# Attention of a fused layer: the eight query blocks of a kv head in rising order of length

## The edit

The list of blocks becomes 0 to 7 in order. Nothing else in the source changes; what is derived from the list (the length of the unit at each place, TensorE's order, the other engines' orders, the order of the loads of x) follows it.

```diff
-ORDER = [TB - 1 - j // 2 if j % 2 else j // 2 for j in range(TB)]
+ORDER = list(range(TB))
```

## The computation

```python
xn = layernorm(x)
q = rope(xn @ Wq.T)                                  # 32 heads of 128
c_kv = xn @ Wdk.T
k = join(rope(xn @ Wkr.T), c_kv @ Wupk.T); v = c_kv @ Wupv.T   # 8 kv heads
p = softmax(where(causal, (q @ k.T) / sqrt(128), -1e9))
out = x + (p @ v) @ Wo.T + (silu(xn @ W_gate.T) * (xn @ W_up.T)) @ W_down.T
```

## Baseline

| what | before |
| --- | --- |
| median time, three runs | 2536.4 us |
| the profiled execution: its time, its span | 2536.75 us, 2534.2 us |
| PE busy | 2425.0 us (96%) |
| VectorE (DVE) busy | 1538.5 us (61%) |
| ScalarE (ACT) busy | 1180.4 us (47%) |
| GpSimd (POOL) busy | 798.9 us (32%) |
| granted TensorE clock, mean | 0.989 |
| T, 576 key blocks: PE busy | 339.6 us |
| PV, 576 key blocks: PE busy | 515.5 us |

### Its profile

One profiled execution on the slowest core, in us unless ns is written; L12 is line 12 of the kernel. 1 busy time (PEld: TensorE's weight loads), 2 busy tenths in 40 slices (PEclk: granted clock), 3 DMA queues, 4 the chain that ended last, 5 costly groups with the idle time before them and its releaser, 6 DMA issues.

```text
span 2534.2 us, 41298 instructions
## 1 busy us (share of the span) xinstructions
PE 2425.0 (96%) x12352; PEld 2008.1 (79%) x12352; DVE 1538.5 (61%) x3993; ACT 1180.4 (47%) x2317; POOL 798.9 (32%) x815
## 2 busy tenths in 40 slices
PE   6999999996899999999999999999999999999999
PEld 5777778775788888878888888788888888888887
DVE  4333232322667677767676776677677767776775
ACT  2433424242444555545454554445455545545544
POOL 1000000000434444434343443434434434344442
PEclk9999999997999999999999999999999999999999
DMA  6536173444211101010101121211101010101000
GB/s 198 161 112 168 56 198 106 124 143 181 96 34 34 39 31 51 34 51 18 51 18 51 34 101 55 81 34 34 51 18 51 34 51 18 51 18 51 1 10 25
DMA packets 93871, 169.22 MB, mean 67 GB/s; under 512 B 6368, under 2 KB 56032, under 8 KB 87904
## 3 DMA queue, kind: packets, MB, share of 16 engines
q1 hardware_dynamic: 91552, 162.55, 20.3%
q10 hardware_dynamic: 2112, 4.19, 0.5%
HBM read 116.39 MB, written 50.33 MB: 66 GB/s over the span
## 4 chain that ended last, share of the span: by engine, by line
PE 71%; issue 3%; DVE 1%; ACT 0%; POOL 0%; DMA 0%; DVEq 0%; SPq 0%; ACTq 0%; POOLq 0%
PE ob L1037 15%; PE scores L1016 15%; PE misc L996 14%; PE misc L1048 14%; PE ptb L1026 10%; PE misc L1003 2%; DVE wo L971 0%; DVE qT L940 0%; DMA wq_raw<-in_wq 0%; DVE oT L949 0%; POOL prob L854 0%; ACT wo L906 0%; DVE nmax L923 0%; DVE q_cos L934 0%; DVE prob L923 0%
## 5 line engine op out<-in xcount | busy, mean ns | idle before, releaser
L854 POOL TENSOR_TENSOR prob<-prob,rinv 128x512 f32<-128x512 f32 (+7 forms) x512 | 579.6, 1148 | 677.0 <-DVE rinv L963 675.5
L882 ACT ACTIVATE prob<-prob,nmax 128x512 f32<-128x512 f32 (+7 forms) x512 | 397.2, 776 | 370.8 <-DVE nmax L923 360.4
L891 ACT ACTIVATE pT<-ptb 128x512 fp32r<-128x512 f32 x576 | 335.3, 594 | 424.1 <-PE ptb L1026 412.6
L1037 PE MATMUL ob<-pT,v_sb 128*128 128x512 f32 x1728 | 515.5, 416 | 0.0
L1016 PE MATMUL scores<-kT,qT 128*128 128x512 f32 (+3 forms) x2304 | 481.9, 349 | 1.2 <-DVE nmax L923 0.7
L945 DVE TENSOR_TENSOR pT<-ptb,pT 128x512 fp32r<-128x512 f32 x576 | 393.5, 686 | 100.8 <-ACT pT L891 94.5
L1016 PEld LDWEIGHTS scores<-kT,qT 128*128 128x128 f32 x2304 | 380.5, 189 | 55.6 <-issue 2.7
L923 DVE CUSTOM_DVE_ANT_0 prob<-scores,mask 128x512 f32<-128x512 f32 (+7 forms) x512 | 381.0, 752 | 38.2 <-issue 35.8
L996 PE MATMUL misc<-wq,xT 128*128 128x512 f32 x1536 | 384.3, 400 | 18.7 <-DVE wq L967 17.1
L1048 PE MATMUL misc<-wo,oT 128*128 128x512 f32 x1536 | 375.3, 393 | 27.6 <-issue 15.0
L996 PEld LDWEIGHTS misc<-wq,xT 128*128 128x128 f32 x1536 | 287.9, 191 | 84.1 <-issue 20.9
(11 more groups left out here) (74 smaller groups left out, 2115.5 us busy)
## 6 DMA issues: line engine op xcount, KB each, us to landing
ff_raw<-in_ffw SPq DMA_DIRECT2D x56, 384.0 KB, 3.0
k_parts<-stage SPq DMA_DIRECT2D x128, 128.0 KB, 2.4
v_parts<-stage SPq DMA_DIRECT2D x64, 256.0 KB, 3.5
wq_raw<-in_wq SPq DMA_DIRECT2D x16, 1024.0 KB, 5.0
kT<-k_parts SPq DMA_DIRECT2D x16, 1024.0 KB, 6.5
v_sb<-v_parts SPq DMA_DIRECT2D x16, 1024.0 KB, 6.5
wo_raw<-in_wo SPq DMA_DIRECT2D x16, 1024.0 KB, 5.0
xT_parts<-xT SPq DMA_DIRECT2D x16, 512.0 KB, 7.2
```

What stands on the lines that cost most here:

```text
L854: nc.gpsimd.tensor_tensor(prob[:, n % 2, h, 0:W], prob[:, n % 2, h, 0:W], rinv[:, hd % 8:hd % 8 + 1].broadcast_to([P, W]), ALU.mult)\
L882: nc.scalar.activation(prob[:, n % 2, j, 0:W], prob[:, n % 2, j, 0:W], ACT.Exp, bias=nmax[:, hd % 8:hd % 8 + 1], scale=-1.0, accum_out=rsu ...
L891: nc.scalar.activation(pT[:, t % 4, HI], ptb[t % 2][:], ACT.Copy).then_inc(pT_hi, 1)
L1037: mm = nc.tensor.matmul(ob[:], v_sb[:, e % 2, x, j], pT[:, t % 4, y], start=(j == 0 and (x, y) == (HI, HI)), stop=(j == i and x == LO))
```

## Timing with the edit

The edit cost 5.9% of the run time.

The kernel became slower: 2686.43 us, the median of four runs (2684.59 to 2688.89), against 2535.6 us (2534.0 to 2538.39) for the kernel before on the same chip. The ratio is 1.0594, 95% interval 1.0576 to 1.0613. The profiled execution of after took 2687.19 us, with a span of 2685.4 us.

The account below looks back on a forecast made before the run. TensorE, busy 96% of the span, was taken to bound the attention; 3.5 us of new waits per kv head, times 16, gave 56 us, less 12 us given back: net 44 us (1.7%), so 2580 us, range 2556 to 2602 us.

Parts of the forecast that it names:

- The uncovered rotation: Query projection to its turning: 2.3 us wait at a head's third unit; with bank and later wait, 56 us in all.
- the time moves only by its waits: TensorE in the attention: block order changes none of its products, so only waits change the time, net 44 us slower.
- What was to be given back: Output projection's waits for oT (12.4 us) and turnings' waits for normalised scores (7.5 us) may shrink, counted as 12 us.
- The way to the other side: Rotation answered sooner in short steps, oT and normalised-score waits gone: about 2518 us; chance of faster 0.09.

## Looking back

### Why the time came out above the prediction

The measured outcome is a kernel 151 us slower (2686.4 against 2535.6 us). Its main cause: TensorE executes in order, and its list hides each handover to VectorE and GpSimd behind products of neighbouring units. With the units rising, the first three of a kv head are short together, too little is left to hide behind, and TensorE's waits grow by 103 us, 54.5 us of them for the rotated queries. The gaps lower TensorE's clock on top: with two gaps of each kv head filled with products of no use, the kernel was 26.6 us faster. That the hiding counts, and not the place of the units alone, was shown both ways: with the query projection moved forward in the rising order the kernel took 2596.0 us, and with the units left in the old order and the projection moved back 2685.9 us.

The prediction was a loss of 44 us, so 107 us were missing: some 50 us in products that took longer, 26 us in waits that it left out, 22 us in what it counted as given back, and 11 us in the waits that it foresaw (together 110 us, as the terms are read from different stretches).

- **The uncovered rotation was foreseen, and nearly its size.** The prediction gave 2.3 us of waiting at the third unit of a head, 0.7 us for the PSUM bank that output projection and query projection share, and 0.5 us two units on, 56 us in all. The trace after has 2.4, 0.78 and 0.91 us, and the lists of waits 54.5 and 12.6 us more than before, 67 us.
- **The step that failed is "the time moves only by its waits".** That the order changes none of the products was right in number, not in time: the same 12352 products kept TensorE busy 50.3 us longer in the stretch of the attention. Some 30 us of that is the clock: behind a gap of 1.86 us the granted clock was 0.64 while an output projection ran, which took 4.4 us instead of 3.0 us, and with the gaps filled the clock of the stretch was 1.00, the projection back at 3.0 us, and TensorE busy for 30.4 us less without the filling products. The sum had no term for this.
- **What was to be given back came out with the wrong sign.** The prediction counted 12 us back from the output projection's wait for oT, the attention output that VectorE splits (12.4 us), and the turnings' wait for normalised scores (7.5 us). The second wait went, the first grew to 28.2 us (and the same wait in the rows without a releaser from 15.0 to 16.8 us). In the timeline the output projection of a head's first unit waits 1.8 to 4.4 us; ahead of oT, ready at 1299.85 us, VectorE still splits weights (1298.04 us) and reduces scores (1298.69 us). At the start of a loop body, where a wait of 3.75 us was looked at, VectorE also sat idle for 1.8 us with no releaser in the trace; what held it wasn't settled.
- **Bank waits in the other direction were left out.** In the odd step behind a head's first unit the output projection follows the query projection with two heads of scores of two key blocks between, 0.87 us, and waits 0.80 us for VectorE to read the bank: 13.9 us in all. Waits of the scores at the start of a loop body (5.9 us, cause not shown) and of the turnings of the normalised scores for the emptying of their bank (6.6 us more) weren't foreseen either.
- **About 20 us of the longer busy time stay open.** With the gaps filled and the mean clock at 1.00, TensorE was still busy 19.9 us longer than before. That a product behind a gap can't begin before the one ahead has ended (an overlap of some 0.2 us in an unbroken run) isn't shown to be the reason. In the old order with the projection moved back, TensorE waited for the rotation 62 times more than before, but was busy only 31.7 us longer, and the lower clock alone accounts for about that: by the mean clocks of the spans (0.978 of 2686.5 us against 0.989 of 2534.2 us) some 62 us more were spent at half the clock, which is 31 us, an estimate.
- **The way to the other side** (a rotation answered sooner in short steps) didn't occur: the query projection ended at 1308.16 us, and the turning began 3.07 us later, as slow as before. Its time, about 2518 us, comes out as 2516.5 us from its own terms (2536.4 less 12.4 and 7.5 us).

By the mean clocks of the spans (0.976 of 2685.4 us after, 0.988 of 2659.2 us with the gaps filled), filling the gaps took away about 65 us at 1.2 GHz. The Trainium skill's page "TensorE: Matmul & The Clock Gate" (Terms) puts the price of throttled time at that time times the missing share of the clock, which gives 33 us here, an estimate; the 30 us of busy time that the filled gaps gave back agree with it.

### What to carry to other kernels

Where an in-order engine's list hides handovers, a reordering has to be costed step by step: for each handover, the latency from a trace against the products left behind it, in both directions of a shared buffer, and first where the shortest pieces meet. A list tuned to one order of the pieces (here even steps for short, odd for long) is part of that order: change both or neither. If TensorE runs without breaks, add a term for its clock when the change opens new gaps (here some gaps of about 1.9 us were followed by half the clock, others not); filling a gap with products of no use tells quickly what the clock is worth.

### What the hardware showed unexpectedly

- The kernel before has a wait of about 1.7 us at the same output projection of each head, and the mean clock of its attention is 1.00. After, a gap of 1.86 us with a gap of 0.80 us nine microseconds ahead of it was followed by a clock of 0.64. One gap by itself did it too: in the old order with the projection moved back, a gap of 1.86 us with no other wait in the six microseconds ahead was followed by a clock of 0.57 over 4 us, while behind a gap of 1.95 us in the same run the clock stayed at 1.00. What decides between the two isn't shown. With gaps of 1.6 to 2.7 us in every even step and bank waits between, long and short units exchanged, the mean clock of the attention was 0.96.
- Turning the identity in a gap was enough to hold the clock: with ten turnings (1.31 us) in place of most of a gap, the granted clock during the projection behind it was 1.00. The Trainium skill's page "TensorE: Matmul & The Clock Gate" (Part 4: PE-mode transpose) says that the full clock doesn't engage for transposes. The float32 turnings of this kernel held a clock that was already full, and for that the measurement decides; no run here shows whether they would raise it.
